# Graph stage of a four-layer GNN kernel: VectorE marks a batch ahead, and degrees are summed with ones as the held weights

## Chip, cores and metric

The kernel runs on one core of one Trainium2 chip. The metric is the device time of one execution in microseconds (us), and the time of a version is the median of its runs. Engines are named as in the profile: PE is TensorE (its matmuls), PEld its weight loads, DVE is VectorE, ACT ScalarE, POOL GpSimd, SP SyncE, whose queue issues most DMAs.

## What is computed

A stack of four graph layers over 1250 nodes with 1024 features and 21250 edges, each with a residual and a layer norm. Two tables of the graph are needed before the layers, and both are built on the chip from the list of edges:

```python
# layer 0: a dense 1024x1024 matrix from the edge list
W = jnp.zeros((OUTDIM, INDIM)).at[row, col].add(nnz_weight)      # row, col = src, dst
x = layernorm(x + x @ W.T + bias)
# layers 2 and 3: sums over neighbours, scaled by degrees
deg = segment_sum(jnp.ones_like(dst), dst, num_segments=n)
dinv = jnp.where(deg > 0, rsqrt(deg), 0)                         # layer 2
deg_inv = 1.0 / jnp.maximum(deg, 1.0)                            # layer 3
agg = segment_sum(h[src], dst, num_segments=n)
```

The kernel turns every sum over neighbours into a product with a table of counts: `counts[src, dst]`, how many edges run from one node to another. The degree of a node is the sum of its column of that table.

## The kernel before

The program is a row of stages, each in a block of its own; all engines meet at the end of a stage. They are `setup` (tables of ranges), `build_graph` (the graph stage, in which the change lies), `front` (layer 0 and the projections of layer 1), the attention of layer 1, and `layers` (layers 2 and 3, most of the time).

`build_graph` walks over 1250 nodes of destination in 29 batches (`BATCHES`) of 4 cells (`BATCH`) of 11 nodes. Edges are sorted by destination, so the edges of a cell are two tiles of 128. For a batch b:

- VectorE, `make_hot(b)` (L357): compares each edge's source (low 7 bits) with 0..127 into `src_hot` (128 x 1024 a batch), then each edge's key (node in the cell, block of the source) with 0..109 into `key_hot` (128 x 880). Both are one-hot tables, each in two buffers that batches take in turn.
- ScalarE, `weigh_hot(b)` (L408): multiplies `src_hot` by the edges' weights into `src_weight`, 8 activations. Only for the first 24 batches (`WEIGHT_BATCHES`), since the dense matrix has 1024 columns.
- TensorE, `add_cells(b)`: 8 matmuls `src_hot` by `key_hot` into `count_ps` (L447), then, in the first 24 batches, 8 matmuls `key_hot` by `src_weight` into `weight_ps` (L457). From batch 24 on, 8 matmuls whose result nobody reads (`fill`, L474) take their place; they move 256 columns each.
- VectorE, one batch later: `add_weights(b-1)` (L372) adds `weight_ps` to `weights_held`, and `add_counts(b-1)` (L366) adds `count_ps` to `counts_t`.
- SyncE stores the weights of each batch, loads back blocks of 128 rows of the finished matrix (`dense_w_lo`, L304), and stores a block of counts (`counts_d`, L323) when it is whole. ScalarE splits each block that came back (`split_weights`, L414).
- TensorE, `add_degrees(j)` (L468), for each of the 10 blocks of 128 nodes once it is whole: 10 matmuls with a piece of `counts_t` as the held weights and `ones`, 2 columns wide, as what is streamed. The degrees of a block come out one to a partition.

Each engine runs its list in the order in which the code issues it, and waits at semaphores: `src_ready`, `key_ready` (marked), `weighted_ready` (weighed), `counted` (count matmuls done), `cells_done` (weight matmuls done), `added`, `weight_out`. Behind the last batch TensorE sums the degrees of the last two blocks and then runs 16 more matmuls of `fill`. VectorE copies the 10 columns of degrees (L384), ScalarE takes their square roots (L423), VectorE the inverses (L387 to L391). SyncE waits until all counts are stored (L326). Then the front stage begins, with ScalarE's L837 and TensorE's L770.

VectorE's loop, which the change reorders:

```python
for b in range(BATCHES):
    make_hot(b)
    if 1 <= b <= WEIGHT_BATCHES:
        add_weights(b - 1)
    if b >= COUNT_LAG:
        add_counts(b - COUNT_LAG)
```

Of the kernel before, what the change touches and what calls it, by code (L numbers as in the profile page):

```python
# [18 lines left out]
ALU = mybir.AluOpType  # L19
# [3 lines left out]
P = 128  # L23
# [9 lines left out]
PAIR = 2 * P  # L33
# [219 lines left out]
def build_graph(nc, g, edge_fields, wt_d, w_hi, w_lo, xt_first, xt_d):  # L253
# [5 lines left out]
    whole_at = [min(-(-(j + 1) * P // (CELL * BATCH)), BATCHES) for j in range(BLOCKS)]  # L259
    weights_at = [-(-(k + 1) * P // (CELL * BATCH)) for k in range(KB)]  # L260
    high_at = [at + 3 for at in weights_at]
    rounds = nc.values_load(g["rounds"][0:1, 0:1], min_val=1, max_val=CELL_ROUNDS)
    with nc.Fori(0, rounds), ExitStack() as ctx:
# [10 lines left out]
        ones = m.sb("ones", [P, 2], F32R)  # L274
# [3 lines left out]
        degree_ps = m.ps("degree_ps", [P, BLOCKS, 2])  # L278
# [6 lines left out]
        degrees_summed, rooted, weight_stored, counts_stored = (  # L285
            m.sem(n) for n in "degrees_summed rooted weight_stored counts_stored".split())
# [42 lines left out]
        def _(dve):  # L329
# [17 lines left out]
            def make_hot(b):  # L347
                s, tiles = b % 2, slice(b * BATCH, (b + 1) * BATCH)
                for hot, held, width, ready in ((src_hot[s], edge_src, P, src_ready),
                                                (key_hot[s], edge_key, CELL_COLS, key_ready)):  # L350
                    if b >= 2 and hot is src_hot[s]:
                        dve.wait_ge(counted, b - 1)
                        dve.wait_ge(weighted_ready, min(b - 1, WEIGHT_BATCHES))
                    elif b >= 2:
                        dve.wait_ge(cells_done, b - 1)
                    wide = [P, 2 * BATCH, width]
                    nc.vector.tensor_tensor(  # L357
                        hot[:, :, :], g["iota"][:, 0:width].unsqueeze(1).to_broadcast(wide),
                        held[:, tiles, :].rearrange("p g t -> p (g t)").unsqueeze(2).to_broadcast(wide),
                        ALU.is_equal).then_inc(ready, 1)  # L360
# [12 lines left out]

            for b in range(BATCHES):
                make_hot(b)
                if 1 <= b <= WEIGHT_BATCHES:
                    add_weights(b - 1)
                if b >= COUNT_LAG:
                    add_counts(b - COUNT_LAG)
            for b in range(BATCHES - COUNT_LAG, BATCHES):  # L380
                add_counts(b)

            dve.wait_ge(degrees_summed, BLOCKS)
            nc.vector.tensor_copy(g["degree"][:, :], degree_ps[:, :, 0])  # L384
# [1870 lines left out]
```

## Time and profile before

| | |
|---|---|
| median of 3 runs | 1523.38 us (1523.0 to 1527.24) |
| profiled execution, its own time | 1529.03 us |
| its span, first to last instruction | 1527.2 us |
| mean granted clock of TensorE | 0.981 of full speed |
| busy share of the span | PE 94%, PEld 76%, DVE 51%, ACT 28%, POOL 16% |
| graph stage in the span | 20.6 to 137.7 us, its 29 batches from 24.15 us on |

The rows of the trace come in four views. A timeline row is: start in us, duration in us, engine, line, operation, out<-in, shapes and count of the merged instructions, and in brackets how long the engine was idle before, and what released it. A row of `PEld` shows the weight loads, which start as TensorE takes up each matmul. SPq rows are DMA issues. Rows of windows give, for a stretch, its length, the busy time (and instructions) of PE, PEld, DVE, ACT and POOL, TensorE's granted clock as a share of full speed (1.00 is 2.4 GHz, 0.50 is 1.2 GHz), the DMA share and GB/s. Rows of groups give count, busy us and mean ns of one. The durations of VectorE instructions overlap by some 0.08 us from one to the next, so that a cadence is read from starts.

### The profile page before, as it was taken

The page shows a single profiled execution, that of the slowest core. Times are in us where ns is not written, and L with a number is a line of the kernel's source. Part 1 is how long each engine was busy: PE and PEld are TensorE (multiplying, and loading weights), DVE is VectorE, ACT ScalarE, POOL GpSimd, SP SyncE. Part 2 cuts the span into 40 slices and gives each one's busy share as a digit, 9 for nine tenths or more (in the row PEclk, how much of TensorE's full clock was granted, in tenths as well). Part 3 has the DMA queues.
Part 4 walks back from the last instruction along what each step waited for, and adds up shares of the span by engine and source line. Part 5 has one row for each costly group of instructions (what it writes and reads, how often), then busy time and mean ns, then how long its engine had stood idle before and what let it go on. Part 6 is the DMA issues. An engine that isn't in the chain of part 4 may idle for free.

```text
span 1527.2 us, 17966 instructions
## 1 busy us (share of the span) xinstructions
PE 1439.1 (94%) x6962; PEld 1157.2 (76%) x6962; DVE 780.9 (51%) x1339; ACT 424.5 (28%) x716; POOL 250.9 (16%) x305
## 2 busy tenths in 40 slices
PE   3998999949999999899999999999999999999995
PEld 3887888836666666688888888888888888888884
DVE  6996777527888888544436622401033232401343
ACT  7771422236666664212111100201200010201000
POOL 3000000047776672000000000000000100000000
PEclk9998999969999999999999999999999999999998
DMA  1666343456655751522126443230076543400352
GB/s 47 174 169 186 124 116 104 114 148 190 183 162 167 206 181 55 165 94 90 55 89 240 160 172 118 83 111 0 1 234 193 197 147 112 145 1 0 106 190 91
DMA packets 101796, 195.44 MB, mean 128 GB/s; under 512 B 26791, under 2 KB 61400, under 8 KB 101712
## 3 DMA queue, kind: packets, MB, share of 16 engines
q1 hardware_dynamic: 77434, 121.01, 26.3%
q0 software_dynamic: 22608, 73.09, 13.8%
q8 instruction: 55, 0.90, 0.3%
q10 hardware_dynamic: 1670, 0.21, 0.1%
q14 instruction: 29, 0.24, 0.0%
HBM read 140.33 MB, written 53.92 MB: 127 GB/s over the span
## 4 chain that ended last, share of the span: by engine, by line
PE 58%; DVE 0%; ACT 0%; issue 0%; POOL 0%; DVEq 0%
PE layers_y_ps L1823 36%; PE layers_y_ps L1844 17%; PE layers_up_ps L1791 2%; PE layers_turn_ps L1807 2%; PE layers_y_ps L1860 1%; PE layers_turn_ps L1779 0%; PE layers_y_ps L1868 0%; DVE layers_parts_lo L1991 0%; DVE layers_y L2024 0%; POOL out L1764 0%; ACT layers_parts_hi L1935 0%; DVE layers_y L574 0%; DVE layers_y L2086 0%; DVE layers_ln_stats L2090 0%; DVE layers_ln_stats L568 0%
## 5 line engine op out<-in xcount | busy, mean ns | idle before, releaser
L1844 PE MATMUL layers_y_ps<-layers_parts_hi,layers_counts 128*128 128x512 f32 x464 | 143.6, 391 | 0.0
L1844 PE MATMUL layers_y_ps<-layers_parts_lo,layers_counts 128*128 128x512 f32 x464 | 143.4, 390 | 0.0
L1253 POOL DMA_INDIRECT attention_got<-xl_d,attention_src x120 | 124.9, 1041 | 48.0 <-issue 33.5
L1823 PE MATMUL layers_y_ps<-layers_w_hi,layers_parts_hi 128*128 128x512 f32 x400 | 126.0, 396 | 0.0
L1823 PE MATMUL layers_y_ps<-layers_w_lo,layers_parts_hi 128*128 128x512 f32 x400 | 123.7, 390 | 0.0
L1823 PE MATMUL layers_y_ps<-layers_w_hi,layers_parts_lo 128*128 128x512 f32 x400 | 123.6, 390 | 0.0
L1844 PEld LDWEIGHTS layers_y_ps<-layers_parts_lo,layers_counts 128*128 128x128 f32 x464 | 87.1, 188 | 18.7
L1844 PEld LDWEIGHTS layers_y_ps<-layers_parts_hi,layers_counts 128*128 128x128 f32 x464 | 86.9, 188 | 18.9
L1253 POOL DMA_INDIRECT attention_got<-xl_d,heads_first_src x64 | 64.4, 1006 | 209.1 <-issue 202.9
L1316 PE MATMUL attention_mix_ps<-attention_weighted,attention_hot 128*110 128x260 f32 x368 | 95.3, 383 | 1.4 <-DVE attention_weighted L1470 1.4
L1283 PE MATMUL attention_row_ps<-attention_bent,edges_att_rows 128*128 128x512 f32 x184 | 94.8, 598 | 0.0
L1997 DVE SCALAR_TENSOR_TENSOR layers_parts_lo<-layers_y_ps,layers_parts_hi 128x1024 fp32r<-128x1024 f32 x16 | 19.6, 1225 | 146.8 <-ACT layers_parts_hi L1941 146.8
L1991 DVE TENSOR_TENSOR layers_parts_lo<-layers_turn_ps,layers_parts_hi 128x1024 fp32r<-128x1024 f32 x24 | 29.4, 1224 | 127.4 <-ACT layers_parts_hi L1935 127.4
L1935 ACT ACTIVATE layers_parts_hi<-layers_turn_ps 128x1024 fp32r<-128x1024 f32 x24 | 24.6, 1026 | 247.9 <-PE layers_turn_ps L1807 247.9
L1316 PEld LDWEIGHTS attention_mix_ps<-attention_weighted,attention_hot 128*110 128x110 f32 x368 | 62.6, 175 | 34.1 <-issue 18.1
L1823 PEld LDWEIGHTS layers_y_ps<-layers_w_lo,layers_parts_hi 128*128 128x128 f32 x400 | 75.1, 188 | 16.4
L1823 PEld LDWEIGHTS layers_y_ps<-layers_w_hi,layers_parts_lo 128*128 128x128 f32 x400 | 75.1, 188 | 16.1
L1823 PEld LDWEIGHTS layers_y_ps<-layers_w_hi,layers_parts_hi 128*128 128x128 f32 x400 | 73.3, 188 | 14.4
L1271 PEld LDWEIGHTS attention_message_ps<-all_ident,attention_got 128*128 128x128 f32 x368 | 46.2, 144 | 45.1 <-issue 37.1
L1271 PE MATMUL attention_message_ps<-all_ident,attention_got 128*128 128x128 f32 x368 | 57.4, 280 | 21.1 <-DMA attention_got<-xl_d,heads_first_src 19.8
L1823 PE MATMUL layers_y_ps<-fetched_w_hi,layers_parts_hi 128*128 128x512 f32 x240 | 76.1, 398 | 0.5 <-DVE layers_parts_lo L1991 0.5
L1823 PE MATMUL layers_y_ps<-fetched_w_lo,layers_parts_hi 128*128 128x512 f32 x240 | 75.5, 395 | 0.0
(317 smaller groups left out, 2803.1 us busy)
## 6 DMA issues: line engine op xcount, KB each, us to landing
layers_counts<-counts_d SPq DMA_DIRECT2D x30, 640.0 KB, 4.1
layers_rest<-x_d SPq DMA_DIRECT2D x23, 512.0 KB, 4.0
x_d<-layers_y POOLq DMA_DIRECT2D x20, 512.0 KB, 2.9
self_d<-layers_y POOLq DMA_DIRECT2D x20, 512.0 KB, 5.2
fetched_x<-x_d SPq DMA_DIRECT2D x17, 512.0 KB, 3.5
fetched_raw<-in_L_gnn_W_self POOLq DMA_DIRECT2D x16, 512.0 KB, 5.7
fetched_raw<-in_L_gnn_W_neigh POOLq DMA_DIRECT2D x16, 512.0 KB, 8.2
heads_dst_wide<-in_dst_held SPq DMA_DIRECT2D x13, 512.0 KB, 3.8
```

Of the source, the lines that this page charges most:

```text
L1253: pool.indirect_dma_start(held(j, a)[:, t, :], None, xl_d, bass.IndirectOffsetOnAxis(src[s][:, a * QUAD + t:a * QUAD + t + 1], 0))\
L1271: nc.tensor.matmul(message_ps[b][:, t * P:(t + 1) * P], held(j, a)[:, t, k * P:(k + 1) * P], g["ident"][:, :], is_transpose=True, start=(t ...
L1283: nc.tensor.matmul(row_ps[j % 2][:, :], g["att_rows"][:, k, (1 - a) * HEADS:(1 - a) * HEADS + P], bent[i % 3][:, :], start=(i % UNITS == 0 ...
L1316: last = nc.tensor.matmul(mix_ps[j % 2][0:2 * SUB, 0:HEADS * (HEAD_DIM + 1)], hot[j % 2][:, t:t + 2, :].rearrange("p t n -> p (t n)"), wei ...
L1791: last = nc.tensor.matmul(up_ps[:, a:a + HALF], rows_in[t % 2][:, k, :], w[k][:, a:a + HALF], start=(k == 0 and p == 0), stop=(k == KH - 1 ...
L1807: last = nc.tensor.transpose(turn_ps[:, k * P:(k + 1) * P], rows_in[:, k * P:(k + 1) * P], g["ident"][:, :])
L1823: last = nc.tensor.matmul(y_ps[n % 2][:, a:a + HALF], rows_in[t][:, k * P:(k + 1) * P], w[k][:, a:a + HALF], start=(k == 0 and p == 0), st ...
L1844: last = nc.tensor.matmul(y_ps[n % 2][:, a:a + HALF], counts[c % 2][:, k, :], part[k][:, a:a + HALF], start=(k == 0 and part is hi), stop= ...
L1860: last = nc.tensor.matmul(y_ps[n % 2][:, a:a + HALF], counts[c % 2][:, k, :], part[k][:, a:a + HALF], start=(k == 0 and part is hi), stop= ...
L1935: nc.scalar.activation(hi[t], turn_ps[:, :], ACT.Copy).then_inc(turned_high, 1)
L1991: nc.vector.tensor_tensor(lo[t], turn_ps[:, :], hi[t].bitcast(F32), ALU.subtract).then_inc(turned_low, 1)
L1997: nc.vector.scalar_tensor_tensor(out=lo[t], in0=y_ps[n % 2][:, :], scalar=scale, in1=hi[t].bitcast(F32), op0=ALU.mult, op1=ALU.subtract).t ...
```

## The change

Three parts, all in `build_graph`:

- VectorE marks the sources of batch b+1 before it adds up batch b-1. `make_hot` falls into `mark_sources` and `mark_keys`; `mark_sources(0)` stands ahead of the loop, and each turn does keys of b, sources of b+1, then the adds. The waits of the two are those that they had.
- Degrees: `ones` is 128 x 128 and is the held operand; `counts_t` is streamed, 256 columns at a time (a pair of blocks), 10 matmuls for a pair, 5 pairs. Every partition of `degree_ps` then holds the same row of degrees. `take_degrees(pair)` brings them to one degree a partition: for each block of the pair a multiplication by the identity with a sum along the row (`tensor_tensor_reduce`). Three pairs are taken within the first 24 batches' loop turns (b = 9, 15, 21), one at b = 27, one at the end. They replace the one copy of L384.
- The `fill` at the end of TensorE's list is 8 matmuls, not 16.

```diff
+    pair_at = whole_at[1::2]
...
-        ones = m.sb("ones", [P, 2], F32R)
+        ones = m.sb("ones", [P, P], F32R)
+        unread = m.sb("unread", [P, 2, P])
...
-        degree_ps = m.ps("degree_ps", [P, BLOCKS, 2])
+        degree_ps = m.ps("degree_ps", [P, 2, PAIR])
...
-            def make_hot(b):
...
+            def mark(hot, held, b, width, ready):
+                wide = [P, 2 * BATCH, width]
+                nc.vector.tensor_tensor(
+                    hot[:, :, :], g["iota"][:, 0:width].unsqueeze(1).to_broadcast(wide),
+                    held[:, b * BATCH:(b + 1) * BATCH, :].rearrange("p g t -> p (g t)").unsqueeze(2).to_broadcast(wide),
+                    ALU.is_equal).then_inc(ready, 1)
+
+            def mark_sources(b):
+                if b >= 2:
+                    dve.wait_ge(counted, b - 1)
+                    dve.wait_ge(weighted_ready, min(b - 1, WEIGHT_BATCHES))
+                mark(src_hot[b % 2], edge_src, b, P, src_ready)
+
+            def mark_keys(b):
+                if b >= 2:
+                    dve.wait_ge(cells_done, b - 1)
+                mark(key_hot[b % 2], edge_key, b, CELL_COLS, key_ready)
...
+            def take_degrees(pair):
+                dve.drain()
+                dve.wait_ge(degrees_summed, pair + 1)
+                for j in range(2):
+                    nc.vector.tensor_tensor_reduce(unread[:, j, :], degree_ps[:, pair % 2, j * P:(j + 1) * P],
+                                                   g["ident"][:, :], 1.0, 0.0, ALU.mult, ALU.add,
+                                                   g["degree"][:, 2 * pair + j:2 * pair + j + 1])\
+                        .then_inc(degrees_taken, 1)
+
+            mark_sources(0)
             for b in range(BATCHES):
-                make_hot(b)
+                mark_keys(b)
+                if b + 1 < BATCHES:
+                    mark_sources(b + 1)
                 if 1 <= b <= WEIGHT_BATCHES:
                     add_weights(b - 1)
                 if b >= COUNT_LAG:
                     add_counts(b - COUNT_LAG)
+                for pair in range(BLOCKS // 2):
+                    if pair_at[pair] + COUNT_LAG + 2 == b:
+                        take_degrees(pair)
             for b in range(BATCHES - COUNT_LAG, BATCHES):
                 add_counts(b)
-
-            dve.wait_ge(degrees_summed, BLOCKS)
-            nc.vector.tensor_copy(g["degree"][:, :], degree_ps[:, :, 0])
+            for pair in range(BLOCKS // 2):
+                if pair_at[pair] + COUNT_LAG + 2 >= BATCHES:
+                    take_degrees(pair)
...
-            def add_degrees(j):
-                pe.wait_ge(added, whole_at[j])
+            def add_degrees(pair):
+                pe.wait_ge(added, pair_at[pair])
+                if pair >= 2:
+                    pe.wait_ge(degrees_taken, 2 * (pair - 1))
                 for a in range(BLOCKS):
-                    last = nc.tensor.matmul(degree_ps[:, j, :], g["counts_t"][:, a, j * P:(j + 1) * P], ones[:, :],
+                    last = nc.tensor.matmul(degree_ps[:, pair % 2, :], ones[:, :],
+                                            g["counts_t"][:, a, pair * PAIR:(pair + 1) * PAIR],
                                             start=(a == 0), stop=(a == BLOCKS - 1))
                 last.then_inc(degrees_summed, 1)
...
-            fill(2 * FILL)
+            fill(FILL)
```

How the lists of instructions move is seen at two places. The first is VectorE in the middle of the batches, before the change: a turn of the loop marks sources and keys of an odd batch (buffers 1), then adds weights and counts of the one before it (buffers 0).

```order
L357 TENSOR_TENSOR build_src_hot1<-edges_iota,build_edge_src 128x1024
L357 TENSOR_TENSOR build_key_hot1<-edges_iota,build_edge_key 128x880
L372 TENSOR_TENSOR held_weights_held<-build_weight_ps0,held_weights_held 110x512
L366 TENSOR_TENSOR held_counts_t<-build_count_ps0,held_counts_t 128x10x44
L357 TENSOR_TENSOR build_src_hot0<-edges_iota,build_edge_src 128x1024
```

After the change, the turn of batch 9, the first that takes a pair of degrees (the ISA rows: the reduction, and the readout of its sum):

```order
L351 TENSOR_TENSOR build_key_hot1<-edges_iota,build_edge_key 128x880
L351 TENSOR_TENSOR build_src_hot0<-edges_iota,build_edge_src 128x1024
L377 TENSOR_TENSOR held_weights_held<-build_weight_ps0,held_weights_held 110x512
L371 TENSOR_TENSOR held_counts_t<-build_count_ps0,held_counts_t 128x10x44
L383 ISA build_unread,all_degree<-build_degree_ps,all_ident 128x128
L383 ISA all_degree 128x1
L383 ISA build_unread,all_degree<-build_degree_ps,all_ident 128x128
L383 ISA all_degree 128x1
L351 TENSOR_TENSOR build_key_hot0<-edges_iota,build_edge_key 128x880
```

The marking of the next batch's sources now stands between the keys of a batch and the adds of the batch behind, and four short instructions stand at the end of such a turn.

The second place is TensorE behind the last batch with weights, before the change, from the matmuls of batch 26 on (`build_turn_ps` is the fill):

```order
L468 MATMUL build_degree_ps<-build_ones,held_counts_t 128x2 x10
L447 MATMUL build_count_ps<-build_key_hot,build_src_hot 128x110 x8
L474 MATMUL build_turn_ps<-edges_pick 128x256 x8
L447 MATMUL build_count_ps<-build_key_hot,build_src_hot 128x110 x8
L474 MATMUL build_turn_ps<-edges_pick 128x256 x8
L468 MATMUL build_degree_ps<-build_ones,held_counts_t 128x2 x20
L474 MATMUL build_turn_ps<-edges_pick 128x256 x16
```

After the change:

```order
L490 MATMUL build_degree_ps<-held_counts_t,build_ones 128x256 x10
L467 MATMUL build_count_ps<-build_key_hot,build_src_hot 128x110 x8
L497 MATMUL build_turn_ps<-edges_pick 128x256 x8
L467 MATMUL build_count_ps<-build_key_hot,build_src_hot 128x110 x8
L497 MATMUL build_turn_ps<-edges_pick 128x256 x8
L490 MATMUL build_degree_ps<-held_counts_t,build_ones 128x256 x10
L497 MATMUL build_turn_ps<-edges_pick 128x256 x8
```

The order is the same; a group of degrees now has 10 matmuls of 256 columns for two blocks instead of 10 of 2 columns for each block, and the last fill is half as long.

## Rows read from the trace of the kernel before

**Rows 1.** Windows: batches 2 to 27, and the stage's end
```profile
32.90:123.70 90.80, 81.10 (x680) 76.84 (x679) 85.54 (x104) 62.86 (x185) 0.00 (x0) 1.00 0.60 166
123.70:137.35 13.65, 12.98 (x60) 12.54 (x59) 2.17 (x7) 0.30 (x1) 0.00 (x0) 0.51 0.31 86
```

**Rows 2.** Waits, 24 to 138 us: who waited for what, us in total, times, longest
```profile
DVE held_weights_held L372 <- PE build_weight_ps L457: 8.6, 15, 3.3
```

**Rows 3.** Timeline of three batches in the middle of the stage
```profile
53.72 1.22 DVE L357 TENSOR_TENSOR build_src_hot<-edges_iota,build_edge_src 128x1024 fp32r<-128x1024 f32 x1
...
56.96 1.21 DVE L357 TENSOR_TENSOR build_src_hot<-edges_iota,build_edge_src 128x1024 fp32r<-128x1024 f32 x1
...
58.21 2.44 ACT L408 ACTIVATE build_src_weight<-build_src_hot,build_edge_weight 128x128 f32<-128x128 f32 x8 [0.79 <-DVE build_src_hot L357]
59.20 1.20 PEld L468 LDWEIGHTS build_degree_ps<-build_ones,held_counts_t 128*128 128x128 f32 x10
...
59.51 0.69 DVE L372 TENSOR_TENSOR held_weights_held<-build_weight_ps,held_weights_held 110x512 f32<-110x512 f32 x1 [0.35 <-PE build_weight_ps L457]
...
60.32 0.97 PEld L447 LDWEIGHTS build_count_ps<-build_key_hot,build_src_hot 128*128 128x128 f32 x8
...
60.56 1.04 ACT L414 ACTIVATE dense_w_hi<-dense_w_lo 128x1024 fp32r<-128x1024 f32 x1
60.64 1.21 DVE L357 TENSOR_TENSOR build_src_hot<-edges_iota,build_edge_src 128x1024 fp32r<-128x1024 f32 x1
...
61.21 1.80 PEld L457 LDWEIGHTS build_weight_ps<-build_src_weight,build_key_hot 128*110 128x110 f32 x16
```

**Rows 4.** Timeline: the first add, and marks of batches 2 and 25
```profile
31.77 0.69 DVE L372 TENSOR_TENSOR held_weights_held<-build_weight_ps,held_weights_held 110x512 f32<-110x512 f32 x1 [3.29 <-PE build_weight_ps L457]
...
32.90 1.22 DVE L357 TENSOR_TENSOR build_src_hot<-edges_iota,build_edge_src 128x1024 fp32r<-128x1024 f32 x1
...
113.97 1.22 DVE L357 TENSOR_TENSOR build_src_hot<-edges_iota,build_edge_src 128x1024 fp32r<-128x1024 f32 x1
```

**Rows 5.** Groups by form, whole span: reductions on VectorE elsewhere, and a small operation
```profile
L1433 DVE CUSTOM_DVE_ANT_0 attention_far<-attention_spread_ps,attention_far,heads_best 128x512 f32<-128x512 f32 x46 | 32.5, 744 | 0.0
...
L1433 DVE DVE_READ_ACCUMULATOR2_ANT attention_unit_max<- 128x1 f32 x92 | 7.6, 83 | 0.0
...
L2004 DVE TENSOR_TENSOR layers_counts<-layers_counts,all_ident 128x128 fp32r<-128x128 f32 x10 | 2.8, 284 | 0.0
```

**Rows 6.** Timeline: a fill at full clock
```profile
114.87 1.01 PEld L474 LDWEIGHTS build_turn_ps<-edges_pick 128*128 128x128 f32 x8 [0.25 <-issue]
```

**Rows 7.** Timeline: the stage's end and the next stage's begin
```profile
124.95 1.82 PEld L447 LDWEIGHTS build_count_ps<-build_key_hot,build_src_hot 128*128 128x128 f32 x8
...
126.99 0.62 DVE L366 TENSOR_TENSOR held_counts_t<-build_count_ps,held_counts_t 128x440 fp32r<-128x440 f32 x1 [2.36 <-PE build_count_ps L447]
...
127.63 0.52 SPq L323 DMA_DIRECT2D counts_d<-held_counts_t  x1
128.73 4.38 PEld L468 LDWEIGHTS build_degree_ps<-build_ones,held_counts_t 128*128 128x128 f32 x20
...
133.06 3.76 PE L474 MATMUL build_turn_ps<-edges_pick 128*128 128x256 f32 x16
...
137.72 1.06 ACT L837 ACTIVATE front_xt_hi<-dense_xt_first 128x1024 fp32r<-128x1024 f32 x1 [3.94 <-PEq L99]
```

**Rows 8.** Waits of the SP queue, 120 to 138 us
```profile
SPq L326 <- DMA counts_d<-held_counts_t: 3.4, 1, 3.4
```

**Rows 9.** Timeline of the front stage: first matmuls of tiles 0 and 1
```profile
138.83 4.02 PE L770 MATMUL front_y_ps<-dense_w_hi,front_xt_hi 128*128 128x512 f32 x16 [2.00 <-ACT front_xt_hi L837]
...
152.79 5.51 PE L770 MATMUL front_y_ps<-dense_w_hi,front_xt_hi 128*128 128x512 f32 x16 [2.46 <-DVE front_y L926]
```

**Rows 10.** A window within the last row of rows 9
```profile
155.00:156.00 1.00, 1.00 (x4) 0.71 (x4) 0.72 (x1) 0.24 (x1) 0.00 (x0) 0.50 0.65 258
```

**Rows 11.** Loads of the blocks of the dense matrix, issue to landing
```profile
DMA to landing us min/median/max: 4.4/4.5/5.1
```

More of the change, by code:

```diff
@@ L284, in build_graph @@
             m.sem(n) for n in "src_ready key_ready weighted_ready counted cells_done added weight_out".split())
-        degrees_summed, rooted, weight_stored, counts_stored = (
-            m.sem(n) for n in "degrees_summed rooted weight_stored counts_stored".split())
+        degrees_summed, degrees_taken, rooted, weight_stored, counts_stored = (
+            m.sem(n) for n in "degrees_summed degrees_taken rooted weight_stored counts_stored".split())
         raw_ready = m.sems("raw_ready", KB)
@@ L345, in _ @@
             dve.drain()
-            def make_hot(b):
[L348 to L360, printed above, removed]
+            def mark(hot, held, b, width, ready):
[13 more added lines that the diff above has]
+                mark(key_hot[b % 2], edge_key, b, CELL_COLS, key_ready)
             def add_counts(b):
@@ L481, in _ @@
                     fill(FILL)
-                for j in range(BLOCKS):
-                    if whole_at[j] + COUNT_LAG + 1 == b:
-                        add_degrees(j)
-            for j in range(BLOCKS):
-                if whole_at[j] + COUNT_LAG + 1 > BATCHES:
-                    add_degrees(j)
-            fill(2 * FILL)
+                for pair in range(BLOCKS // 2):
+                    if pair_at[pair] + COUNT_LAG + 1 == b:
+                        add_degrees(pair)
+            for pair in range(BLOCKS // 2):
+                if pair_at[pair] + COUNT_LAG + 1 > BATCHES:
+                    add_degrees(pair)
+            fill(FILL)
 def picked(g, first, end):
```

## The prediction, made before the changed kernel ran

> **What bounds the kernel now.** I read the busy shares first (TensorE 94% of the span, VectorE 51%), but these are means over stages, and the change lies in one stage. All engines meet at a stage's end, so what the graph stage loses or gains goes into the end one for one; the windows tell what limits it. While the batches run, VectorE is busy 85.54 of 90.80 us and TensorE 81.10, at a granted clock of 1.00 [rows 1]: VectorE sets the pace, though with holes. The waits give the holes one name: VectorE's add of the weights waits for TensorE's weight matmuls, 8.6 us in 15 waits [rows 2]. One such turn shows why [rows 3]: VectorE marks a batch and at once wants the weights of the batch behind; between lie ScalarE's weighing (2.44 us) and TensorE's matmuls (1.80 us), so the add at 59.51 stood idle for 0.35 us. Marks of a turn without a wait begin 3.24 us apart (53.72, 56.96), those of the turn with this one 3.68 (56.96, 60.64). From batch 2 to batch 25 there are 23 turns in 113.97 - 32.90 = 81.07 us [rows 4], 3.52 us each.
>
> At the end the limit is another. In the last 13.65 us TensorE's granted clock is 0.51 [rows 1], its lower level, 1.2 GHz. It fell in the batches without weights and stayed while 20 matmuls of 2 columns ran for the degrees. Eight count matmuls took 1.82 us instead of 0.97, 20 degree matmuls 4.38 us where 10 took 1.20 before, and 16 of the fill 3.76 us [rows 3, 6, 7]. TensorE's fill ended the stage, at 133.06 + 3.76 = 136.82, and the next began at 137.72. SyncE had been ready earlier: its last store was issued at 127.63 + 0.52 and it waited 3.4 us for it, until 131.55 [rows 7, 8].
>
> **The change, part by part.** First, the marks. With the sources of b+1 marked before the adds of b-1, ScalarE can weigh a batch while VectorE does the adds and the next keys, and TensorE's weight matmuls are due a good microsecond before VectorE asks for them. TensorE needs 0.89 us for counts (60.32 to 61.21), 1.80 for weights; ScalarE 2.44 for a batch and 1.04 for a split every third, 2.8 together [rows 3]. Both fit in 3.24, so I take the turns at 3.24: 23 x 3.24 = 74.52, a gain of 6.55 us. Moreover the marks of batch 2 (1.22 us, of which the overlap with the next takes some 0.1) can run in the 3.29 us that VectorE idles ahead of its first add [rows 4], and each later mark stays one step ahead: 1.1 us. Sum 7.65 us; the bounds are nothing, if another wait takes the place, and these 7.65.
>
> The splits hide only if their blocks have landed. Now a split starts about 60.56 - 53.7 = 6.9 us after its load's issue (which stands right beside the mark at 53.72); in the new order ScalarE comes some 2.1 us earlier against the adds, so after 4.8 us, and loads take 4.4 to 5.1 [rows 3, 11]. At worst 0.3 us of wait, inside ScalarE's idle 0.79.
>
> Second, the reductions of degrees on VectorE, which stand in its pace. Before, they were one copy of 10 columns. The like operation in the attention stage takes 0.744 us for 512 columns, plus 0.083 for the readout; a small operation on 128 columns takes 0.284 [rows 5]. The marks show 1.2 us for 1024 columns and the adds 0.69 for 512, about 1 ns a column, so 128 columns should take 0.744 - 0.38 = 0.36 us. With readout, overlap and a drain I take 0.8 us for a pair; the bounds are 2 x 0.284 = 0.6 and 2 x (0.744 + 0.083) = 1.65. Four pairs lie ahead of the last add: 3.2 us of loss (2.4 to 6.6). The wait on the degree matmuls inside them should be short, as these follow the weight matmuls that VectorE has just waited for, and VectorE adds for 1.1 us before it asks.
>
> Third, the degrees on TensorE. The fill has the new shape, 256 columns against 128 held: 8 in 1.01 us [rows 6], so 10 take 1.25 us for a pair where before 2 x 1.12 went. That is a gain on an engine that does not set the pace: nothing in itself. But the matmuls now move 256 columns where they moved 2, in just the stretch where the clock fell. I take it that the clock stays up until the last batch. Then the last counts take 1.0 instead of 1.8 us, behind a shorter fill: without the 2.36 us wait the last add would come 1.7 us earlier [rows 7].
>
> Fourth, the end. From the end of the last add (127.61) to the next stage (137.72) there are 10.1 us. At full clock TensorE needs 1.25 for the degrees, some 0.3 of latency, and 1.0 for the halved fill: 2.6 us. VectorE's way (degrees, a pair of reductions, root and inverses) is 1.5 + 0.8 + 0.9 = 3.2. So SyncE's wait for the last store becomes the last, 131.55 - 127.61 = 3.9 us, plus 0.9 from there to the next stage as before: 4.8 [rows 7, 8]. Gain 5.3 us.
>
> Back goes something at the start of the front stage. TensorE would stand idle for about 3.2 us between its fill and the first matmul (2.00 before). An idle of 2.46 us was followed by the lower clock, and 16 matmuls took 5.51 us instead of 4.02 [rows 9, 10]. Up to 2 us may be lost in tile 0. There TensorE waited those 2.46 us for VectorE's add, which takes 1.2, so VectorE was the later one by about 1.2 us, and hides that much. I take 0.9 us as lost.
>
> Sum: 7.65 - 3.2 + 1.7 + 5.3 - 0.9 = 10.5 us. Against the profiled execution's own 1529.03 that is 1518.5. The median shown lies 5.65 us below that execution. If the gap is the same for every kernel, the median comes to 1512.9. But the stretch at the lower clock cost that execution about as much (1.7 for the last add, 2.1 for degrees, 1.8 for the fill: 5.6), and if the runs behind the median did not have it, their gain is only 10.5 - 5.6 = 4.9, and the time 1518.5 again. The cause of the stretch is in the kernel, so most runs should have some of it: I take 1514.5, nearer the first, and 1511.5 to 1518.5 as this case's own range.
>
> **The rivals.** (A) The clock falls at the end all the same, and the front stage begins at the lower level, since half of the last fill is gone. For it: the batches without weights stay as they were, and the idle ahead of the front stage grows. Then the last counts, the degrees and the fill take 0.8 + 1.2 + 1.0 us more, partly beside SyncE's 3.9, so some 2 us, and tile 0 another 2: 4 us less gain, 1516 to 1521. The Trainium skill's TensorE: Matmul & The Clock Gate, section HAM oscillation, says that bursts of matmuls separated by waits start each time at the lower clock; by that rule this case would be the rule, not the exception, and the drop in [rows 10] behind an idle of 2.46 us agrees.
>
> (B) The wait only moves. `mark_sources` waits for the counts and the weighing of the batch two before, and stands ahead of the adds in VectorE's list; `mark_keys` waits for its weight matmuls. If one of these comes late by what the add waited before, the 6.55 us do not come, while the reductions cost 3.2. For it: ScalarE's and TensorE's chains are 2.8 and 2.7 of 3.24 a turn. Against it: each has slack. Gain 4 to 5 us: 1518 to 1521.
>
> (C) Slower, by one mechanism: the clock falls early, at the first batches without weights, and stays down into the front stage. At the lower clock a batch there needs 1.8 us of counts and, by half of 3.76, 1.9 of fill on TensorE [rows 7], with the waits between them about 4 us, where VectorE needs 2.6 (3.24 without the add of weights); 5 batches lose 7 us, degrees and fills 4, the first two tiles of the front stage 4 to 8. From about 11 us lost on, that is when the low clock reaches from before batch 25 to past tile 0, it outweighs the gain of the other parts: 1524 to 1530. Against it: the clock held until 123.70, into batch 28, with degrees that moved 2 columns [rows 1].
>
> That the change does not do what it says I leave out: in the lists of instructions the marks stand ahead and the degrees have their new shape.
>
> **How the numbers follow.** Forecast 0.60, (A) 0.20, (B) 0.14, (C) 0.06. 0.3% is 4.6 us, about what a measurement of this kernel can tell from no change, so faster means below 1518.8. All of the forecast, two thirds of (A) and a quarter of (B) lie there: 0.76. Within 0.3%: 0.19; slower: 0.05, from (C). The range takes the forecast's 1511.5 to 1518.5, widened below to 1510 for reductions at their lower bound and above to 1521 for (A) and (B); what is left out is (C) and some of the edges.
>
> **What would show it.** Right: marks of sources 3.24 us apart in turns without a reduction, no wait of the weight adds behind the first, reductions of about 0.36 us, a granted clock of 1.00 until the last store, and a next stage that begins some 11 us earlier and is released by SyncE's store. Wrong: waits of `src_hot` or `key_hot` on TensorE or ScalarE (B), 0.50 in the last windows (A, C), or reductions near 0.8 us each.

## The result, and the profile after

The changed kernel took 1522.09 us in the median of 19 runs (1518.37 to 1523.95); the kernel before, 19 runs beside them, 1526.97 (1520.66 to 1532.16). The ratio is 0.9972, 95% interval 0.9961 to 0.9983: some 4.3 us faster (the two medians lie 4.9 apart), where 10.5 had been worked out and 8.9 stood between the forecast and the three runs then known. Those three lay low: 1523.38 is 3.6 us under the median of 19.

The profiled execution took 1523.31 us, its span is 1521.5 (1527.2 before); the mean granted clock is 0.981, as before. The next stage begins at 130.66 us instead of 137.72 [rows 7], 7.1 us earlier, where the terms ahead of it gave 11.45.

The windows of the graph stage. The columns are busy time, with instructions, of PE, PEld, DVE, ACT and POOL; then the granted clock, the DMA share and GB/s:

```profile
34.16:110.50 76.34, 68.64 (x582) 65.02 (x580) 75.94 (x105) 58.03 (x177) 0.00 (x0) 1.00 0.64 177
110.50:121.00 10.50, 9.88 (x45) 9.62 (x46) 7.54 (x12) 2.34 (x2) 0.00 (x0) 0.52 0.60 173
121.00:130.66 9.66, 6.18 (x48) 5.77 (x48) 3.34 (x14) 0.31 (x2) 0.00 (x0) 0.99 0.32 89
```

Up to 110.50, in the batches with weights, VectorE is now busy 75.94 of 76.34 us; before, over batches 2 to 27, it was 85.54 of 90.80 [rows 1]. Its holes are gone there. Then TensorE drops to its lower level, 1.2 GHz, for most of the batches without weights, and VectorE has holes there, 7.54 of 10.50. Before, the low stretch stood behind that, from 123.70 on. It was not removed; it moved forward, and only the very end is at full clock.

The timeline shows the turns of the middle as they were forecast, and the price of a pair of reductions (start, duration, engine, line, operation, output and inputs; in brackets the idle time before and what ended it):

```profile
53.61 1.22 DVE L351 TENSOR_TENSOR build_src_hot<-edges_iota,build_edge_src 128x1024 fp32r<-128x1024 f32 x1
...
54.74 0.68 DVE L377 TENSOR_TENSOR held_weights_held<-build_weight_ps,held_weights_held 110x512 f32<-110x512 f32 x1
...
56.38 1.25 PEld L490 LDWEIGHTS build_degree_ps<-held_counts_t,build_ones 128*128 128x128 f32 x10
...
56.85 1.22 DVE L351 TENSOR_TENSOR build_src_hot<-edges_iota,build_edge_src 128x1024 fp32r<-128x1024 f32 x1
...
58.58 0.60 DVE L371 TENSOR_TENSOR held_counts_t<-build_count_ps,held_counts_t 128x440 fp32r<-128x440 f32 x1
...
59.33 0.29 DVE L383 CUSTOM_DVE_ANT_0 build_unread<-build_degree_ps,all_ident 128x128 f32<-128x128 f32 x1
59.55 0.08 DVE L383 DVE_READ_ACCUMULATOR2_ANT all_degree<- 128x1 f32 x1
59.55 0.28 DVE L383 CUSTOM_DVE_ANT_0 build_unread<-build_degree_ps,all_ident 128x128 f32<-128x128 f32 x1
...
60.74 1.22 DVE L351 TENSOR_TENSOR build_src_hot<-edges_iota,build_edge_src 128x1024 fp32r<-128x1024 f32 x1
```

Marks are 56.85 - 53.61 = 3.24 us apart, and the add at 54.74 waits for nothing. The turn with a pair takes 60.74 - 56.85 = 3.89: a pair costs 0.65 us. The waits between 24 and 140 us (who for whom, us in total, times, longest) say the same and name the new ones:

```profile
DVE build_unread L383 <- PE build_degree_ps L490: 4.5, 2, 2.6
...
DVE held_weights_held L377 <- PE build_weight_ps L477: 2.3, 1, 2.3
...
DVE held_counts_t L371 <- PE build_count_ps L467: 1.3, 1, 1.3
DVE build_src_hot L351 <- PE build_count_ps L467: 0.4, 1, 0.4
```

Of the 15 waits of the weights' add [rows 2] the first is left. The others are new, and all lie at the end:

```profile
108.54 0.68 DVE L377 TENSOR_TENSOR held_weights_held<-build_weight_ps,held_weights_held 110x512 f32<-110x512 f32 x1
...
110.79 1.61 PEld L467 LDWEIGHTS build_count_ps<-build_key_hot,build_src_hot 128*128 128x128 f32 x8 [1.01 <-issue]
...
114.36 1.82 PEld L467 LDWEIGHTS build_count_ps<-build_key_hot,build_src_hot 128*128 128x128 f32 x8
...
118.14 2.25 PEld L490 LDWEIGHTS build_degree_ps<-held_counts_t,build_ones 128*128 128x128 f32 x10
...
120.72 0.29 DVE L383 CUSTOM_DVE_ANT_0 build_unread<-build_degree_ps,all_ident 128x128 f32<-128x128 f32 x1 [2.58 <-PE build_degree_ps L490]
...
124.06 0.62 DVE L371 TENSOR_TENSOR held_counts_t<-build_count_ps,held_counts_t 128x440 fp32r<-128x440 f32 x1 [1.31 <-PE build_count_ps L467]
...
125.07 1.25 PEld L490 LDWEIGHTS build_degree_ps<-held_counts_t,build_ones 128*128 128x128 f32 x10
...
130.66 1.06 ACT L860 ACTIVATE front_xt_hi<-dense_xt_first 128x1024 fp32r<-128x1024 f32 x1 [3.19 <-PEq L99]
...
131.76 5.42 PE L793 MATMUL front_y_ps<-dense_w_hi,front_xt_hi 128*128 128x512 f32 x16 [4.29 <-ACT front_xt_hi L860]
```

Before the change, the last add of weights and the last but one of counts stood here:

```profile
112.83 0.69 DVE L372 TENSOR_TENSOR held_weights_held<-build_weight_ps,held_weights_held 110x512 f32<-110x512 f32 x1 [0.34 <-PE build_weight_ps L457]
...
124.01 0.61 DVE L366 TENSOR_TENSOR held_counts_t<-build_count_ps,held_counts_t 128x440 fp32r<-128x440 f32 x1
```

The last add of weights is 4.29 us earlier than before (108.54 against 112.83). Then counts take 1.61 and 1.82 us instead of 0.97, ten degree matmuls 2.25 instead of 1.25, and the reductions of the fourth pair stand behind them with 2.58 us of idle. From that add to the last add of counts pass 15.52 us, before 14.16 (126.99 - 112.83): 1.4 us are given back. From the end of the last add to the next stage it is 5.98 us instead of 10.1, a gain of 4.1. SyncE's queue shows what ends the stage:

```profile
SPq L328 <- DMA counts_d<-held_counts_t: 4.3, 1, 4.3
```

4.29 - 1.36 + 4.13 = 7.06 us, as read from the two starts. Of these 5.7 remain in the span. From its start to the last matmuls of `front_y_ps` the front stage takes 160.2 us instead of 160.8. But ScalarE begins on the attention stage at 316.86 instead of 322.83, 186.2 us behind that start instead of 185.1, so the front stage as a whole is 1.1 us longer. Near its end the granted clock is 0.50 from about 298.7 to 302.1, and ScalarE waits longer than at the same place before (the second row):

```profile
301.94 0.38 ACT L892 ACTIVATE front_xr_hi<-front_xr_ps 128x256 fp32r<-128x256 f32 x1 [3.09 <-PE front_xr_ps L568]
```

```profile
308.29 0.38 ACT L869 ACTIVATE front_xr_hi<-front_xr_ps 128x256 fp32r<-128x256 f32 x1 [1.80 <-PE front_xr_ps L545]
```

The profiles of some kernels below have this late fall (the long last fill, the longer fill in the change) and those of others do not (the marks alone, degrees alone), so whether the change brings it stays open. The attention stage, whose code is the same, takes between 280.8 and 283.3 us from its first to its last matmuls in the profiles of the change and of the first eight kernels below (280.9 before); a difference of that size cannot be put down to the change.

### The profile page after: what moved, and what is told of

It reads as the page before. It is cut to its first block, busy times and chain, and to the rows that moved or that the text cites. A ratio compares the mean times of both kernels' runs of the same rounds, so it can differ in the third digit from the quotient of the medians.

```text
span 1521.5 us, 17877 instructions
## 1 busy us (share of the span) xinstructions
PE 1432.8 (94%) x6904; PEld 1151.1 (76%) x6904; DVE 782.1 (51%) x1358; ACT 424.2 (28%) x716; POOL 250.5 (16%) x305
## 4 chain that ended last, share of the span: by engine, by line
PE 58%; DVE 0%; ACT 0%; issue 0%; POOL 0%; DVEq 0%
PE layers_y_ps L1846 36%; PE layers_y_ps L1867 17%; PE layers_up_ps L1814 2%; PE layers_turn_ps L1830 2%; PE layers_y_ps L1883 1%; PE layers_turn_ps L1802 0%; PE layers_y_ps L1891 0%; DVE layers_parts_lo L2014 0%; DVE layers_y L2047 0%; POOL out L1787 0%; ACT layers_parts_hi L1958 0%; DVE layers_y L597 0%; DVE layers_y L2109 0%; DVE layers_ln_stats L591 0%; DVE layers_ln_stats L2113 0%
```

## The experiments

The theory, as the runs left it: the new order of the marks is worth what was forecast, and the reductions on VectorE take part of it away, some in the pace and some by the lower clock in the batches without weights. The rivals: the streamed degree matmuls do it; the halved last fill does it; the marks bring less than their turns say. Times in a line are the median of the kernel's runs, its range, and the ratio to the kernel before on the same chip with the 95% interval. The experiments ran on three chips, on which the kernel before had medians of 1524.61 (marks alone, degrees alone, the long fill and the longer fill in the change), 1525.18 (no reductions, marks and reductions, the longer fill with the marks, marks a second time) and 1526.6 us (the last two). Across chips a difference of medians of a us or two therefore says little, and the ratios are compared beside it.

**Marks alone.** The kernel before, with the change's `mark_sources` and `mark_keys` and nothing else:

```diff
+            mark_sources(0)
             for b in range(BATCHES):
-                make_hot(b)
+                mark_keys(b)
+                if b + 1 < BATCHES:
+                    mark_sources(b + 1)
```

> The marks of the change alone; degrees as before (20 matmuls of 2 columns at the end, one copy), last fill of 16. Theory 1 (the marks carry the gain, and the clock falls at the end whatever the degrees' shape): turns 3.24 us apart, last add some 7 us earlier, the end as long as before (about 10 us from the last add to the next stage): 5 to 7 us faster than before, so at least as fast as the whole change (4.3). Rival (the degrees' new shape is worth some us through the clock): this one loses that and is slower than the whole change, 1 to 3 us faster than before.

Measured: 1515.75 us (6 runs, 1514.38 to 1518.44), 0.9936 (0.9912 to 0.9959). Its windows, and its end:

```profile
34.17:110.50 76.33, 72.35 (x630) 70.11 (x629) 76.33 (x96) 58.09 (x177) 0.00 (x0) 1.00 0.67 184
110.50:121.00 10.50, 9.81 (x82) 9.33 (x81) 7.38 (x9) 2.34 (x2) 0.00 (x0) 1.00 0.60 171
121.00:124.80 3.80, 2.54 (x21) 2.33 (x20) 0.63 (x4) 0.30 (x1) 0.00 (x0) 1.00 0.34 96
```

```profile
32.05 0.69 DVE L376 TENSOR_TENSOR held_weights_held<-build_weight_ps,held_weights_held 110x512 f32<-110x512 f32 x1 [1.96 <-PE build_weight_ps L464]
...
106.62 0.68 DVE L376 TENSOR_TENSOR held_weights_held<-build_weight_ps,held_weights_held 110x512 f32<-110x512 f32 x1
...
116.66 0.60 DVE L370 TENSOR_TENSOR held_counts_t<-build_count_ps,held_counts_t 128x440 fp32r<-128x440 f32 x1
...
118.11 0.61 DVE L370 TENSOR_TENSOR held_counts_t<-build_count_ps,held_counts_t 128x440 fp32r<-128x440 f32 x1 [0.85 <-PE build_count_ps L454]
...
119.13 2.32 PEld L475 LDWEIGHTS build_degree_ps<-build_ones,held_counts_t 128*128 128x128 f32 x20
...
121.37 1.97 PEld L481 LDWEIGHTS build_turn_ps<-edges_pick 128*128 128x128 f32 x16
...
124.80 1.06 ACT L844 ACTIVATE front_xt_hi<-dense_xt_first 128x1024 fp32r<-128x1024 f32 x1 [2.69 <-PEq L99]
```

The 24 adds of weights span 106.62 - 32.05 = 74.57 us, forecast as 74.52. And in this execution the clock stays at 1.00 to the stage's end (it falls at 127.1, in the front stage), with the old degrees: 20 degree matmuls take 2.32 us instead of 4.38, the fill 1.97 instead of 3.76 [rows 7]. One part of the change is worth more than the whole: 1526.97 x 0.9936 would be about 9.8 us under the kernel before.

**Marks alone, a second time**, the same kernel beside the later experiments:

> The kernel of the marks alone once more, beside the three others: 5 to 10 us under before; the turn of a batch 3.24 us, the next stage at about 124.8 us if the clock holds, up to 4 us later if it falls.

Measured: 1516.76 (1514.73 to 1524.2), 0.9949 (0.993 to 0.9967). Here 9 of the 12 executions have a mean granted clock of 0.984 to 0.987 and took 1514.7 to 1517.2 us; those at 0.982, 0.978 and 0.978 took 1519.7, 1523.3 and 1524.2. So the clock can fall in this kernel too. A mean of 0.984 does not rule it out: the profiled execution (1516.67 us, 0.984) is at 0.50 from 120.4 to 130.6, behind the last add, and its next stage begins at 126.58, 1.8 us later than in the first profile and within the 4 us expected for a fall.

**Degrees alone.** The change with `make_hot` in the old order and the last fill at 16:

```diff
-            mark_sources(0)
...
-                mark_keys(b)
-                if b + 1 < BATCHES:
-                    mark_sources(b + 1)
+                make_hot(b)
...
-            fill(FILL)
+            fill(2 * FILL)
```

> Degrees of the change, marks as before, last fill of 16. Theory 1: the reductions partly fill VectorE's waits for the weights, the end is shorter by the missing half of the degree matmuls, but the clock falls as before: between 1 us slower and 2 us faster than before. Rival (streamed degrees hold the clock up): 3 to 5 us faster, granted clock 1.00 until the last store.

Measured: 1527.53 (1524.43 to 1528.91), 1.001 (0.9993 to 1.0027): nothing. In its profile the granted clock is down from about 117 to 127 us, and the next stage begins at 136.77, 1 us earlier than before.

**The long last fill.** The change with `fill(2 * FILL)` at the end:

> The change with the last fill of 16 as before. Theory 1: the last fill runs beside SyncE's wait for the last store, so within 1 us of the change. Rival (the halved fill gives the gain back: the front stage starts at the lower clock): front's first 16 matmuls take about 4.0 us instead of 5.4, and the kernel is 1 to 2 us faster than the change, 5.5 to 6.5 faster than before.

Measured: 1521.69 (1518.22 to 1524.62), 0.9977 (0.9961 to 0.9992), no different from the change. Front's first 16 matmuls take 5.52 us in its profile, not the 4.0 of the rival. The halved fill neither earns nor costs anything that can be seen.

**A longer fill in the batches without weights.** The change, with this one line:

```diff
                 if WEIGHT_BATCHES <= b < BATCHES:
-                    fill(FILL)
+                    fill(12)
```

> The change with 12 fill matmuls instead of 8 in each batch without weights, so that TensorE is busy nearly all of VectorE's 2.6 us. Theory 1: the clock stays up in these batches, the last add comes some 3 us earlier than in the change (about 121.5 us), 7 to 8 us faster than before. Rival (the fall has another cause than the idle of these batches): the clock falls as in the change and the longer fill costs 1 to 3 us: 1 to 3 us faster than before.

Measured: 1520.24 (1518.35 to 1522.55), 0.996 (0.9941 to 0.9979). In the profile the clock stays at 1.00 through the stage, the last add begins at 120.85 instead of 124.06 and the next stage at 127.46 instead of 130.66. The 3.2 us between these two executions show what the clock takes there. Over all runs the gain is less: the ratios differ by 0.0012, 1.8 us, inside the intervals, and 6.1 us under the kernel before is short of the 7 to 8 expected. So the clock's share in the change's own time is not clear of the noise.

**No reductions.** The change's marks and streamed degree matmuls, one copy of 10 columns in place of the reductions (the kernel leaves out the degrees), last fill 16:

```diff
-            def take_degrees(pair):
...
-                if pair >= 2:
-                    pe.wait_ge(degrees_taken, 2 * (pair - 1))
...
+            dve.wait_ge(degrees_summed, BLOCKS // 2)
+            nc.vector.tensor_copy(g["degree"][:, :], degree_ps[:, 0, 0:BLOCKS])
```

> The change with its marks and its streamed degree matmuls, but without the ten reductions on VectorE (one copy of wrong columns stands in for them, so the degrees are left out of what is computed), last fill of 16. Theory 1 (the reductions stand in VectorE's pace and the rest is neutral): last add 2.6 us earlier than in the change at the same clock, as fast as the marks alone (about 9 us under before). Rival (streamed degrees leave TensorE idle for 1.2 us a pair, and the clock falls sooner): the clock falls in the batches without weights or before, and it stays 2 to 4 us above the marks alone.

Measured: 1516.92 (1514.15 to 1521.33), 0.9949 (0.9933 to 0.9966): the same as the marks alone. So the streamed matmuls are not what costs; the reductions are, 0.0023 or 3.5 us by the ratios. The clock does fall in this profile too, from 110.3 to 117.0, and the last two adds of counts wait 1.76 and 1.55 us, yet the next stage begins at 126.95. VectorE has no reductions here that wait for slow degree matmuls, but the low stretch is also shorter than the change's (111.0 to 121.2); which of the two makes the difference in this execution is not shown.

**Marks and reductions.** The other way round: the marks alone, old degrees, and four pairs of reductions of a constant tile whose result nothing uses, in the batches where the change has them:

```diff
+            def reduce_pair():
+                dve.drain()
+                for j in range(2):
+                    nc.vector.tensor_tensor_reduce(unread[:, j, :], g["ident"][:, :], g["ident"][:, :], 1.0, 0.0,
+                                                   ALU.mult, ALU.add, spare[:, j:j + 1])
...
+                if b in (9, 15, 21, 27):
+                    reduce_pair()
```

> The marks alone, with degrees as before, plus four pairs of reductions on VectorE at batches 9, 15, 21 and 27 that read the identity and whose result nobody uses. Theory 1: each pair costs 0.66 us as in the change's rows, last add 2.6 us later than with the marks alone, the time 2 to 3.5 us above it. Rival (the cost lies in the degree matmuls and the clock): within 1 us of the marks alone.

Measured: 1524.43 (1518.0 to 1527.52), 0.998 (0.9959 to 1.0001). The pairs wait for nothing and cost 0.65 us each, 2.6 in all, and the median is 7.7 us above that of the marks alone measured beside it; by the ratios (0.998 against 0.9949) it is 4.7, with intervals that overlap a little. Nine of the 12 executions have a mean clock of 0.976 to 0.982 and took 1523.5 to 1527.5 us, where nine of the marks alone had 0.984 or more; the three at 0.983 to 0.985 took 1518.0 to 1519.3, which is 1.2 to 2.6 above the marks alone. Its end in the profile:

```profile
119.98 1.82 PEld L464 LDWEIGHTS build_count_ps<-build_key_hot,build_src_hot 128*128 128x128 f32 x8
...
122.01 0.62 DVE L372 TENSOR_TENSOR held_counts_t<-build_count_ps,held_counts_t 128x440 fp32r<-128x440 f32 x1 [2.46 <-PE build_count_ps L464]
...
123.76 4.38 PEld L485 LDWEIGHTS build_degree_ps<-build_ones,held_counts_t 128*128 128x128 f32 x20
...
128.02 3.53 PEld L491 LDWEIGHTS build_turn_ps<-edges_pick 128*128 128x128 f32 x16
...
132.74 1.06 ACT L854 ACTIVATE front_xt_hi<-dense_xt_first 128x1024 fp32r<-128x1024 f32 x1 [3.94 <-PEq L99]
```

Each of these stands at the lower level, as before the change [rows 7]. Against the marks alone the degree matmuls lose 4.38 - 2.32 = 2.1 us and the fill 3.53 - 1.97 = 1.6. The clock fell at 116.7, ahead of the fourth pair (117.53), and each of the first three had cost no more than its 0.65 us.

**The longer fill under these two.** `fill(12)` in the batches without weights, with the marks alone:

> The marks alone with 12 fill matmuls instead of 8 in each batch without weights. If the clock falls in these batches in some executions of the marks alone, this is 0.5 to 2 us faster; if the marks alone hold it already, within 0.5 us. TensorE then needs 0.9 + 1.5 + 0.25 us a batch, just VectorE's 2.65, so it should not be slower by more than 1 us.

Measured: 1518.01 (1515.09 to 1519.23), 0.994 (0.9919 to 0.9961): no different from the marks alone. In its profile the clock is at 1.00 up to the last fill. And with the marks and the four pairs:

> The marks alone and the four pairs of reductions whose result nothing uses, as in the run before, and 12 matmuls of the fill instead of 8 in each batch without weights. If the reductions cost 0.66 us a pair in VectorE's pace (2.6 us) and all that they cost beyond it is the lower clock in those batches, then TensorE is busy enough with the longer fill to keep its clock: granted clock 1.00 until the degree matmuls, degree matmuls in about 2.3 us, next stage near 127.5 us, and the median 2.5 to 3.5 us above the marks alone, 1518.5 to 1520. If the reductions cost the 7 to 9 us by something other than the clock, the median stays at 1523 to 1525, as without the longer fill.

Measured: 1519.95 (1516.77 to 1520.84), 0.9946 (0.9927 to 0.9964). All 12 executions have a mean clock of 0.983 or more, against three of 12 with the old fill. In the profile the stage's end runs at 1.00 (columns as in the windows above), and the degrees take 2.32 us again:

```profile
118.00:123.00 5.00, 4.70 (x40) 4.50 (x40) 3.70 (x9) 1.89 (x2) 0.00 (x0) 1.00 0.45 131
124.00:128.00 4.00, 4.00 (x37) 4.00 (x36) 0.63 (x4) 0.30 (x1) 0.00 (x0) 1.00 0.56 164
```

```profile
124.22 2.32 PEld L485 LDWEIGHTS build_degree_ps<-build_ones,held_counts_t 128*128 128x128 f32 x20
```

So four pairs of reductions that cost 7.7 us (4.7 by the ratios) with the old fill cost 1.9 with the longer one (1519.95 - 1518.01, on two chips; 0.9 by the ratios), which the noise does not tell from their 2.6 us of pace. What stood between was the clock. The expected start of the next stage, 127.5, was missed in that one execution (129.54): a weights' add at 37.00 waited 1.76 us there, behind weight matmuls in the stage's first batches that took twice their 1.80 [rows 3], although the granted clock stands at 1.00 in every window there:

```profile
33.16 3.48 PEld L474 LDWEIGHTS build_weight_ps<-build_src_weight,build_key_hot 128*110 128x110 f32 x16
...
37.00 0.69 DVE L378 TENSOR_TENSOR held_weights_held<-build_weight_ps,held_weights_held 110x512 f32<-110x512 f32 x1 [1.76 <-PE build_weight_ps L474]
```

**A later take.** The change, with the fourth pair's reductions moved from batch 27 to behind the last add:

```diff
-                dve.wait_ge(degrees_summed, pair + 1)
+                dve.wait_ge(degrees_summed, pair + 1 if pair < 3 else BLOCKS // 2)
...
-                    if pair_at[pair] + COUNT_LAG + 2 == b:
+                    if pair < 3 and pair_at[pair] + COUNT_LAG + 2 == b:
...
-                if pair_at[pair] + COUNT_LAG + 2 >= BATCHES:
+                if pair >= 3:
```

> The change, with the fourth pair's reductions taken from batch 27 to the end, behind the last add and after all degree matmuls are done. In the change's profile VectorE waited 2.6 us for the fourth pair's degree matmuls in batch 27, at the lower clock, and the pair itself costs 0.66 us. If that wait is what turns the lower clock into lost time on VectorE, the last add comes 2.5 to 3.3 us earlier and the median is about 1518 to 1519.5. If the lower clock holds up the last counts by itself, and the wait only moves to them, the last add comes less than 1 us earlier and the median is 1521 to 1522.5.

Measured: 1521.82 (1515.61 to 1524.54), 0.996 (0.994 to 0.998). The two adds of counts that follow in its timeline:

```profile
121.65 0.62 DVE L371 TENSOR_TENSOR held_counts_t<-build_count_ps,held_counts_t 128x440 fp32r<-128x440 f32 x1 [3.18 <-PE build_count_ps L467]
...
125.43 0.62 DVE L371 TENSOR_TENSOR held_counts_t<-build_count_ps,held_counts_t 128x440 fp32r<-128x440 f32 x1 [3.16 <-PE build_count_ps L467]
```

The wait of 2.58 us is gone and two of 3.2 have come for the counts themselves: at the lower clock TensorE is what VectorE waits for in these batches, whatever asks. The last add comes 1.4 us later than in the change, which neither expectation had; but the low stretch of this execution lasted until 128.3, where the change's ended at 121.2. The median says the second expectation; the ratio's interval holds a gain of up to 5 us on the change as well as none, so the size stays open.

## Why the prediction was wrong

**The marks: right.** Turns of 3.24 us, no wait of the weights' add behind the first, 74.57 us for 23 turns against the 74.52 worked out. The extra 1.1 us for the first mark is real but late: the first add of weights came no earlier (32.04; 31.77 before [rows 4]), while in the marks alone the last but one add of counts, which waits for nothing in either kernel, comes at 116.66 instead of 124.01, 7.35 us earlier, near the 7.65. It can be used only where VectorE still sets the pace at the end. Rival B has no support: only `src_hot` waits once, 0.4 us.

**The reductions: price right, effect missed.** 0.28 to 0.29 us each where 0.36 was taken, 0.65 a pair where 0.8 was. But they were booked as 3.2 us of pace and nothing else. Beside the marks they cost 7.7 us by the medians and 4.7 by the ratios, 1.9 and 0.9 when the clock is held up, and 2.6 by their rows.

**The clock: the step that failed.** "I take it that the clock stays up until the last batch" was the assumption under the term of 1.7 us, and under much of the 5.3 at the end. In the change's profile the clock fell as batch 25's counts began, so from the last add of weights to the last add of counts the time grew by 1.4 us instead of falling: by the prediction's terms, 0.8 for the fourth pair against 1.7, it should have fallen by 0.9, a miss of 2.3. The change with the longer fill shows the step by itself: its clock held, that stretch took 12.50 us instead of 15.52, and the next stage began at 127.46, 10.3 us earlier than before where 11.45 had been worked out. With the marks alone the last add waited 0.85 us instead of 2.36, so 1.5 of the 1.7 came there. The low stretch is rival C's place (the first batches without weights), but it ended before the last count matmuls, and cost far less than C's 11 us. The streamed degrees, whose 256 columns were to help, leave TensorE less to do: from 104.00 to 110.50 us the marks alone have 49 matmuls, the change 40 and the kernel without reductions 39, as ten serve for a pair of blocks where twenty did. The last two have the fall just behind that, the first has none in this profile. But that is not the whole cause: the marks with reductions have 50 matmuls there and fell at 116.7, and the marks alone fell at 120.4 in their second profile. What decides when the clock falls stays open.

**The end: mechanism right, size 1.2 us off.** SyncE's store became the last, as forecast; from the last add it took 5.98 us and not 4.8, of that 4.3 in the wait itself where 3.4 was read from before [rows 8]. The 0.3 us of latency taken ahead of the last degrees was 0.39 here, from the add's end at 124.68 to 125.07. As the longer last fill changed nothing, TensorE's fill is indeed off the path.

In the profile then, 11.45 us were forecast for the start of the next stage and 7.06 came: 2.3 lost in the batches without weights, 1.2 at the end, and 1.0 for the first mark and the pairs up to the last add of weights (4.29 instead of 7.65 - 2.4 = 5.25). Together that is the 4.4 missing.

**The front stage.** Its first matmuls were at the lower clock, 5.42 us instead of 4.02 [rows 9], as feared; but the kernel before has a low stretch of its own in tile 1 [rows 9, 10] and the change has none there, so up to the last matmuls of `front_y_ps` the 0.9 us taken for it did not show. That the stage as a whole became 1.1 us longer, with the fall near its end, was in no term. The Trainium skill, TensorE: Matmul & The Clock Gate, section HAM oscillation, describes bursts of matmuls behind waits for data that are long enough to bring the lower clock, so that each starts at it; this start, behind an idle of 4.29 us, agrees. The length of the wait alone does not decide here: the same 16 matmuls took 4.01 us behind 3.02 us in the kernel with the later take, and 5.52 us behind 3.04 with the long fill.

**The frame.** The forecast subtracted from a median of three runs that was 3.6 us too low; of the 7.6 us between 1514.5 and 1522.09, the other 4.0 are gain that did not come. The case named beside it, a gain of only 4.9 us if the runs behind the median did not have the low stretch, is the gain that came, but by luck: the stretch moved forward instead.

The best kernel here is the marks alone: 0.9936 and 0.9949 in two measurements, against 0.9972 for the whole change.

## What to carry to other kernels

When a change adds work to the engine that sets the pace, price it twice: its own time, and what another engine does with its clock beside it; here 2.6 us of small reductions on VectorE cost 5 to 8 us beside the marks, and 1 to 2 when TensorE was given more to do, because TensorE lost its clock just where its matmuls were needed next. Why the reductions bring that fall is not shown; a plain delay of the same length was not tried. A term that rests on the clock staying up needs its own row from the same stretch, since a stretch at the lower level that a change drives from one place may turn up in another. And test a bundle by its parts: the reordering was worth more than the bundle.

## What the runs showed of the hardware that was not expected

- TensorE busy for most of a stretch can still lose its clock, and the same busy time need not. From 108 to 114 us the marks alone and the marks with reductions both have TensorE busy 5.13 of 6.00 us; the first kept 1.00 to the end of the stage, the second dropped at 116.7, and a second profile of the first dropped at 120.4. What tells them apart within the same busy share stays open; with four more matmuls a batch the clock held through the batches without weights in all three profiles that had them.

```profile
108.00:114.00 6.00, 5.13 (x40) 4.57 (x39) 6.00 (x7) 0.00 (x0) 0.00 (x0) 1.00 0.82 234
```

```profile
108.00:114.00 6.00, 5.13 (x40) 4.58 (x39) 6.00 (x8) 0.15 (x1) 0.00 (x0) 1.00 0.67 177
114.00:120.00 6.00, 5.70 (x37) 5.45 (x37) 5.42 (x11) 2.34 (x2) 0.00 (x0) 0.72 0.37 124
```

The first line is of the marks alone, the other two of the marks with reductions.

- A lower clock need not cost as long as it lasts. The kernel without reductions was at the lower level for 6.8 us, from 110.3 to 117.0, and its next stage began at 126.95, 2.2 us behind the marks alone.
- Matmuls can take nearly twice their time in a window whose granted clock is 1.00. In all profiles here the stage's first 8 count matmuls take 1.92 to 1.93 us, from about 26.5 us on, and the next group 1.1 in most of them, while the granted clock of the windows there reads 1.00. Whether the record leaves out a stretch at the lower level or something else slowed them stays open; the time of a known group of matmuls is a second sign to read beside the clock.
- A reduction of 128 columns with its sum kept takes 0.28 to 0.29 us and 0.08 for the readout, but a pair with its drain holds VectorE for 0.65 us.
